# Delta-rule tiles of 128 tokens: two 64-row solves built from pairs of 32-row inverses, in place of four 32-row solves

## The diff under test

In `phase_bi` the inverses are also stored transposed ("turned"). In `phase_cd` a block of 64 rows gets one inverse: its off-diagonal 32x32 part is made from the two 32-row inverses and the gram block between them, by two matmuls for each head and half (`cross`, then `fold`), each evacuated by ScalarE. A tile then has two 64-row solves and one carry. The inverses are loaded into the two halves of a wider, zeroed tile by four DMAs a tile, and half of the turned ones by two more. Three tensors of the gate go from two buffers to one, and the order table has new numbers.

```diff
@@ more_scratch
-              "inverse": (tokens // P, P // CUT * 4 * CUT * CUT)}
+              "inverse": (tokens // P, P // CUT * 4 * CUT * CUT),
+              "turned": (tokens // P, P // CUT * 4 * CUT * CUT)}
@@ phase_bi, sync
                     sp.dma_start(sets_v["inverse"][g], T[:, g].rearrange("p a b -> p (a b)"))\
                       .then_inc(S["inverse_stored"], 16)
+                    sp.wait_ge(S["turned_ready"], g + 1)
+                    sp.dma_start(sets_v["turned"][g], turned[:, g].rearrange("p a b -> p (a b)"))\
+                      .then_inc(S["inverse_stored"], 16)
@@ phase_bi, vector
                 if n % TURNS == TURNS - 1:
                     ins.then_inc(S["inverse_ready"], 1)
+                    dve.wait_ge(S["inverse_ready"], g + 1)
+                    dve.tensor_copy(turned[:, g], T[:, g].rearrange("p a b -> p b a")).then_inc(S["turned_ready"], 1)
@@ the order table
-CD_SHARES = [("load", 0.01), ("keys", 0.01), ("load_src", 4.107), ("turn_qk", 3.266), ("gram", 0.01), ("kS", 4.226),
-            ("solve0", 1.618), ("carry1", 1.35), ("solve1", 1.744), ("carry2", 2.211), ("solve2", 1.651),
-            ("carry3", 2.426), ("solve3", 2.18), ("o", 0.01), ("dS", 1.409), ("stats", 0.01),
...
-CD_DEPTH, CD_LEAD, CD_SKEW = 7.037, 0.265, 0.044
+CD_SHARES = [("load", 0.01), ("keys", 0.01), ("load_src", 4.92), ("turn_qk", 2.542), ("gram", 0.04), ("cross", 1.2),
+            ("fold", 1.558), ("kS", 0.687), ("solve0", 1.7), ("carry1", 1.881), ("solve1", 1.7),
+            ("o", 0.079), ("dS", 0.99), ("stats", 0.19), ("l2", 7.0), ("turn_x", 1.6), ("base", 2.21),
...
+CD_DEPTH, CD_LEAD, CD_SKEW = 7.2, 0, 0.04
@@ phase_cd
+    HALF = 2 * CUT
+    HALVES = P // HALF
-    LOADS = 5 * 16
+    LOADS = (4 + 3 * HALVES) * 16
...
-        inverse = slots("inverse", [P, H, CUT], QKS)
+        inverse = slots("inverse", [P, H, 2, CUT], QKS)
+        forward = slots("forward", [P, H, CUT], QKS)
+        cross = slots("cross", [P, H, CUT], 2)
-        xT = slots("xT", [P, C, LANES, P], 2)
+        xT = slots("xT", [P, C, LANES, P], 1)
-        statsT = slots("statsT", [P, LANES, P], 2)
+        statsT = slots("statsT", [P, LANES, P], 1)
-        base_x = slots("base_x", [P, C, BOTH], 2)
+        base_x = slots("base_x", [P, C, BOTH], 1)
@@ phase_cd, sync: load(s)
+                if s == 0:
+                    sp.wait_ge(made, 1)
...
-                sp.dma_start(inverse[s % SLOTS][:], inverse_v[lane_of[s]][tile_of[s]]).then_inc(x_in[s % QKS], 16)
+                whole, other = inverse_v[lane_of[s]][tile_of[s]], turned_v[lane_of[s]][tile_of[s]]
+                for half in range(HALVES):
+                    for odd in range(2):
+                        rows = slice(half * HALF + odd * CUT, half * HALF + (odd + 1) * CUT)
+                        sp.dma_start(inverse[s % SLOTS][rows, :, odd], whole[rows]).then_inc(x_in[s % QKS], 16)
+                    rows = slice(half * HALF, half * HALF + CUT)
+                    sp.dma_start(forward[s % SLOTS][rows], other[rows]).then_inc(x_in[s % QKS], 16)
@@ phase_cd, gpsimd
-            for zeros in u_sb[0:2] + stats[0:4]:
+            for zeros in u_sb[0:2] + stats[0:4] + inverse[0:QKS]:
                 pool.memset(zeros[:], 0.0)
@@ phase_cd, scalar
+            def crossed(s):
+                for half in range(HALVES):
+                    rows = slice(half * HALF + CUT, (half + 1) * HALF)
+                    src_ = full(act, s, f"cross{half}")
+                    done_with(act.activation(cross[s % SLOTS][rows].rearrange("p h d -> p (h d)"), src_[rows, 0:H * CUT],
+                                             ACT.Copy), s, f"cross{half}")
+            def folded(s):
+                for half in range(HALVES):
+                    rows = slice(half * HALF, half * HALF + CUT)
+                    src_ = full(act, s, f"fold{half}")
+                    done_with(act.activation(inverse[s % SLOTS][rows, :, 1],
+                                             src_[rows, 0:H * CUT].rearrange("p (h d) -> p h d", h=H), ACT.Copy, scale=-1.0), s, f"fold{half}")
             def solved(b):
-                    rows = slice(b * CUT, (b + 1) * CUT)
+                    rows = slice(b * HALF, (b + 1) * HALF)
@@ phase_cd, tensor
+            def cross_blocks(s):
+                sl = s % SLOTS
+                in_sbuf(pe, s, "G1")
+                dst = [open_bank(s, f"cross{half}", "G0") for half in range(HALVES)]
+                for h in range(H):
+                    for half in range(HALVES):
+                        even, odd = (slice(half * HALF + n * CUT, half * HALF + (n + 1) * CUT) for n in range(2))
+                        ins = pe.matmul(dst[half][odd, h * CUT:(h + 1) * CUT], grams[sl][even, h % 2, h // 2, 0, odd],
+                                        forward[sl][even, h], start=True, stop=True)
...
+            def fold_blocks(s):
...
+                        ins = pe.matmul(dst[half][even, h * CUT:(h + 1) * CUT], cross[sl][odd, h],
+                                        inverse[sl][odd, h, 1], start=True, stop=True)
...
             def solve(b):
-                    sl, rows = s % SLOTS, slice(b * CUT, (b + 1) * CUT)
+                    sl, rows = s % SLOTS, slice(b * HALF, (b + 1) * HALF)
+                    in_sbuf(pe, s, f"fold{b}")
-                        ins = pe.matmul(dst[rows, h * DH:(h + 1) * DH], inverse[sl][rows, h], z[sl][rows, h],
+                        ins = pe.matmul(dst[rows, h * DH:(h + 1) * DH], inverse[sl][rows, h].rearrange("p e j -> p (e j)"), z[sl][rows, h],
             def carry(b):
-                    sl, rows = s % SLOTS, slice(b * CUT, (b + 1) * CUT)
-                    known = slice(0, b * CUT if b < 3 else P)
-                    if b == 1:
-                        in_sbuf(pe, s, "G1")
+                    sl, rows, known = s % SLOTS, slice(b * HALF, (b + 1) * HALF), slice(0, b * HALF)
```

More of the change, by code:

```diff
@@ L1026, in phase_bi @@
     sets_v = {n: scratch[n].rearrange("(g n) (q m) -> g (n q) m", g=SETS, m=SIDE)
-              for n in ("below", "inverse")}
+              for n in ("below", "inverse", "turned")}
     v_v = scratch["v"].rearrange("(n p) (g c) -> g p n c", p=OUTS, c=CH)
@@ L1073, in phase_bi @@
         T = sb("T", [P, SETS, CUT, CUT])
+        turned = sb("turned", [P, SETS, CUT, CUT])
         product = [sb(f"product{g}", [P, SIDE // 2]) for g in range(SETS)]
@@ L1078, in phase_bi @@
         names = ["squares_ready", "ssq_ready", "coef_ready", "kn_ready", "below_ready",
[L1079 removed]
+                 "inverse_ready", "turned_ready", "inverse_stored", "dve_chain", "pool_chain"]
         S = {n: sem(n) for n in names}
@@ L1186, in _ @@
                 sp.wait_ge(coef_stored[m], 16 * STEPS // SLOTS)
-            sp.wait_ge(S["inverse_stored"], 16 * SETS)
+            sp.wait_ge(S["inverse_stored"], 2 * 16 * SETS)
         @block.gpsimd
@@ L1459, in phase_bi @@
     banks.count = plan.uses
-CD_SHARES = [("load", 0.01), ("keys", 0.01), ("load_src", 4.107), ("turn_qk", 3.266), ("gram", 0.01), ("kS", 4.226),
-            ("solve0", 1.618), ("carry1", 1.35), ("solve1", 1.744), ("carry2", 2.211), ("solve2", 1.651),
-            ("carry3", 2.426), ("solve3", 2.18), ("o", 0.01), ("dS", 1.409), ("stats", 0.01),
[L1466 to L1469, removed]
-CD_DEPTH, CD_LEAD, CD_SKEW = 7.037, 0.265, 0.044
+CD_SHARES = [("load", 0.01), ("keys", 0.01), ("load_src", 4.92), ("turn_qk", 2.542), ("gram", 0.04), ("cross", 1.2),
[3 rows of a table added]
+            ("logits", 1.6), ("turn_logits", 1.2), ("softmax", 2.42), ("mix", 1.319), ("rms", 3.009),
+            ("oT", 2.463), ("Wo", 2.52), ("lnC_stats", 1.738), ("lnC", 0.609), ("lnD_stats", 0.09),
+            ("lnD", 11.26)]
+CD_DEPTH, CD_LEAD, CD_SKEW = 7.2, 0, 0.04
 CD_TOGETHER = ("turn_x", "base", "statsT", "pre", "pre1", "pre2", "pre3", "logits",
                "turn_logits", "softmax")
-CD_MOE_LATE, CD_MOE_UP, CD_MOE_DOWN = 0.699, 2.212, 2.051
+CD_MOE_LATE, CD_MOE_UP, CD_MOE_DOWN = 0.655, 2.633, 2.465
 def phase_cd(nc, w, k, scratch, out, out_moe, batches, banks):
@@ L1544, in phase_cd @@
         jobs_of[f"moe_up{j}"] = [f"moe_up{j}"]
-    for b in range(BLOCKS):
+    jobs_of |= {"cross": ["cross0", "cross1"], "fold": ["fold0", "fold1"]}
+    for b in range(HALVES):
         jobs_of |= {f"solve{b}": [f"solve{b}"], f"carry{b}": [f"carry{b}"]}
@@ L1552, in phase_cd @@
     in_v = {n: tiles(scratch[n]) for n in ("xb", "q", "k", "v", "short", "long", "coef")}
-    inverse_v = scratch["inverse"].rearrange("(l t) (h p j) -> l t p h j", l=LANES, h=H, j=CUT)
+    inverse_v, turned_v = (scratch[n].rearrange("(l t) (h p j) -> l t p h j", l=LANES, h=H, j=CUT)
+                           for n in ("inverse", "turned"))
     y_v = tiles(out)
@@ L1734, in load @@
                     sp.wait_ge(bank_full[plan.bank(s - QKS, "qkT")], plan.filled(s - QKS, "qkT"))
-                    last = f"solve{BLOCKS - 1}"
+                    last = f"solve{HALVES - 1}"
```

(31 more changed lines are left out.)

## The program it belongs to

```python
def _delta_chunkwise(q, k, v, beta):        # chunks of 32 tokens
    q = _l2norm(q); k = _l2norm(k)
    v = v * beta[..., None]; kb = k * beta[..., None]
    ...
    A = jnp.where(tri_lo_strict, kb @ jnp.swapaxes(k, -1, -2), 0.0)
    inv = jax.scipy.linalg.solve_triangular(eye + A, eye, lower=True, unit_diagonal=True)
    u = inv @ v
    w = inv @ kb
    def step(S, xs):
        qi, ki, ui, wi = xs
        attn = jnp.where(tri_lo, qi @ jnp.swapaxes(ki, -1, -2), 0.0)
        u_i = ui - wi @ S
        o = qi @ S + attn @ u_i
        return (S + jnp.swapaxes(ki, -1, -2) @ u_i, o)
```

## The kernel as it stood

| what | us |
|---|---|
| time, median of 3 runs (lowest to highest) | 984.76 (979.66 to 1018.21) |
| the profiled execution's own time | 981.29 |
| span of its slowest core | 979.2 |
| TensorE matmul busy in the span | 778.3 (79%) |
| TensorE weight loads busy | 644.4 (66%) |
| VectorE busy | 577.6 (59%) |
| ScalarE busy | 387.8 (40%) |
| GpSimd busy | 321.7 (33%) |
| first solve starts, last solve starts | 571.0, 872.6 |

### One profiled run, no edit

How to read it: one execution, slowest core, us unless ns; L and a number is a source line. 1 busy time by engine, 2 the same in 40 slices (tenths; PEclk the granted TensorE clock), 3 DMA queues, 4 the chain that set the end, 5 groups by cost and what they waited for, 6 DMA issues and landing times. The chain is left out here.

```text
span 979.2 us, 16754 instructions; the slowest of 8 cores (971.5 to 979.2 us)
## 1 busy us (share of the span) xinstructions
PE 778.3 (79%) x6088; PEld 644.4 (66%) x6088; DVE 577.6 (59%) x1777; ACT 387.8 (40%) x855; POOL 321.7 (33%) x499
## 2 busy tenths in 40 slices
PE   3597999989998885548875079888799989987776
PEld 2476877878787764437764057766677767766665
DVE  0478378786786853633357626568667686583510
ACT  1242354635544443326432012434365354554430
POOL 2022131221221221016540102155664666556530
PEclk9599899999999997767577555659699999988978
DMA  6200001010101100178885977301130321000000
GB/s 152 74 1 1 23 1 46 20 44 11 45 11 33 45 11 32 43 177 173 161 144 85 134 174 217 71 1 38 45 82 2 82 61 33 12 12 11 11 22 11
DMA packets 127584, 57.70 MB, mean 59 GB/s; under 512 B 88784, under 2 KB 126480, under 8 KB 127248
## 3 DMA queue, kind: packets, MB, share of 16 engines
q1 hardware_dynamic: 127504, 56.63, 25.0%
HBM read 38.69 MB, written 17.92 MB: 58 GB/s over the span
## 5 line engine op out<-in xcount | busy, mean ns | idle before, releaser
L409 POOL TENSOR_TENSOR a_shift<-a_mean_var,a_eps 128x2 f32<-128x2 f32 x32 | 6.6, 206 | 295.0 <-DVE a_mean_var L673 295.0
L690 DVE SCALAR_TENSOR_TENSOR a_cv<-a_raw,a_taps,a_cv 128x256 f32<-128x256 f32 x144 | 68.1, 544 | 7.5 <-ACT a_cv L556 6.7
L1781 POOL TENSOR_TENSOR c_stats<-c_l2sq,half 128x16 f32<-128x16 f32 x16 | 46.7, 2922 | 74.8 <-DVE c_l2sq L2058 74.8
L2347 PE MATMUL c_bank<-c_moe_xT,c_moe_w 128*128 128x256 f32 x256 | 63.4, 400 | 1.3 <-ACT c_moe_xT L1940 1.3
L770 PE MATMUL a_bank<-a_w,a_hidden 128*128 128x256 f32 x256 | 57.4, 382 | 3.1 <-ACT a_hidden L538 3.1
L2364 PE MATMUL c_bank<-c_moe_w,c_moe_hidden 128*128 128x256 f32 x256 | 59.8, 385 | 0.0
L883 PE MATMUL a_bank<-a_turned,a_w 128*128 128x256 f32 x256 | 57.0, 381 | 1.3 <-ACT a_turned L494 1.3
L1870 ACT ACTIVATE c_u<-c_bank 32x256 f32<-32x256 f32 x64 | 24.0, 375 | 83.5 <-PE c_bank L2254 82.8
L770 PEld LDWEIGHTS a_bank<-a_w,a_hidden 128*128 128x128 f32 x256 | 48.0, 190 | 12.3 <-ACT a_hidden L538 6.1
L2347 PEld LDWEIGHTS c_bank<-c_moe_xT,c_moe_w 128*128 128x128 f32 x256 | 49.7, 200 | 9.3 <-ACT c_moe_xT L1940 1.6
L883 PEld LDWEIGHTS a_bank<-a_turned,a_w 128*128 128x128 f32 x256 | 48.0, 190 | 8.1 <-ACT a_turned L494 1.8
(11 more groups left out here) (301 smaller groups left out, 1963.0 us busy)
## 6 DMA issues: line engine op xcount, KB each, us to landing
c_moe_w<-in_moe_w SPq DMA_DIRECT2D x2, 2048.0 KB, 13.8
a_x<-in_x SPq DMA_DIRECT2D x8, 256.0 KB, 4.5
a_w<-in_w SPq DMA_DIRECT2D x2, 1024.0 KB, 10.6
scratch_xb<-a_xb SPq DMA_DIRECT2D x8, 256.0 KB, 2.1
scratch_q<-a_qkv_rows SPq DMA_DIRECT2D x8, 256.0 KB, 2.8
scratch_k<-a_qkv_rows SPq DMA_DIRECT2D x8, 256.0 KB, 2.7
scratch_v<-a_qkv_rows SPq DMA_DIRECT2D x8, 256.0 KB, 2.9
i_qk<-scratch_q SPq DMA_DIRECT2D x16, 128.0 KB, 4.6
```

The lines of the kernel that those rows point to most:

```text
L690: ins = dve.scalar_tensor_tensor(cv[s][:, n, c], raw[s][:, n, c, j:j + TOK], taps[:, n, c, j:j + 1], cv[s][:, n, c], ALU.mult, ALU.add)
L1781: pool.tensor_tensor(stats[s % SLOTS][:, :, 0, :, 3], l2sq[s % SLOTS][:].rearrange("p (s h) -> p h s", s=SRC), k["half"][:].rearrange("p ( ...
L2347: ins = pe.matmul(dst[:, n * TOK:(n + 1) * TOK], moe_w1[:, ch, m * P:(m + 1) * P], moe_xT[:, ch], start=(ch == 0), stop=(ch == C - 1))
```

## Forecast, written ahead of the run

The prediction took TensorE's instruction stream to set the last stage's pace: 982 us, less 20 net on TensorE, less 8 in the fill, plus 6 at the start, gives 960 us, with 938 to 982 us for 8 in 10.

## Timing with the edit

Slower: a run takes 6.7% more time than it did.

The changed kernel takes 1051.65 us (median of 4 runs, 1047.57 to 1074.16), the kernel before took 986.09 us beside it (median of 4 runs, 979.66 to 1018.21). The ratio is 1.067, with a 95% interval of 1.058 to 1.077: slower by 65.6 us, where 960 us was forecast and 938 to 982 us was the range. The profiled execution took 1047.57 us.

What follows compares the result with a forecast made beforehand.

Steps and rivals of the forecast that it cites:

- TensorE's instruction stream sets the pace: Last stage, 600 to 900 us: TensorE, busy 85 to 94 of each 100 us, is the limit; 20 us less work there.
- Both have room: Last stage: VectorE loses 32 of 48 subtractions (13 us), ScalarE swaps 32 wide evacuations for 64 narrow; neither limits.
- The sizes on TensorE: Last stage: 40 us of solves and carries leave, cross and fold add 20 us (bounds 7 and 41); net 20 less.
- 8 us back in the fill: Filling of the last stage, where TensorE waits for the recurrence: the shorter chain of solves gives back 8 us.
- The start: Turned copy and store, ten loads a tile, memsets, and cross and fold ahead of the first solve: 6 us added.
- The strongest way to the other side: Cross and fold cost 81 ns a record (41 us), small loads delay the start 15 us: about 990 us.

## Review

### Why the prediction was wrong

**Main cause.** The kernel became slower because of the new static order that came with the new operations, and to about a quarter (17.2 of 67.3 us) because of two of them, cross and fold. All of the loss is in the last stage, `phase_cd`. With every operation of the change kept and the order of the kernel before put back, the new operations spread so that two tiles' recurrences overlap on TensorE, the stage took 438.1 us in place of 486.7; before the change it took 419.4. So the order carries 48.6 of the 67.3 us, and the whole kernel was then 2.2% slower than before (1.7% to 2.7%) and not 6.7%. The traces show where the order acts. From the exponent of a pair of tiles to its output rows it took 32.1 us before, 38.1 us in the new order and 32.6 us in the restored one; from there, through the store and the next loads, which stand behind it, to the next pair's exponent 8.2, 9.6 and 9.3 us. In the new order TensorE also stands for 47.6 us ahead of the solves, against 8.6 before and 5.5 in the restored order, but that wait is not the loss by itself: with the recurrence spread out in the new order it was 1.4 us, and the stage was longer still. The old work in the new order, its four solves and three carries squeezed into the room of two and one, took 16% longer than before. Whether the gate's three tensors with one buffer in place of two add to the loss in the new order was not tried; in the restored order they are single too.

**The step that failed: "TensorE's instruction stream sets the pace", so 20 us less of it are 20 us less of time.** TensorE was busy for 85 to 94 of each 100 us in the stage, and the prediction read that as the limit. It was not. With cross and fold left out as well, in the restored order, TensorE was busy for 319.6 us of the stage in place of 357.6 before the change, and the stage took 420.9 us in place of 419.4; the mean distance from one pair of tiles to the next was 40.05 us in place of 40.08. A high busy share did not show how much of the time would fall with it. By the traces a loop through all engines sets the distance: exponent, softmax, mixing, projection, output rows, their store, the loads behind it, the keys, and behind these on GpSimd the next exponent. Without cross and fold its first part, to the output rows, is 1.2 us shorter a turn than before (30.9 against 32.1), and its second, with ten loads a tile in place of five, 1.7 us longer (9.9 against 8.2). The little that the loop gained in its first part it lost again in its second. TensorE spent the rest standing, 34.2 us of it behind ScalarE's mixing, which waits for the softmax (11.2 us before). That the loop sets the pace is read from its waits; no run shortened it alone. The Trainium skill ("Perfetto Trace Analysis", section "Optimization Strategies") says: "When the matmul engine is idle waiting for other engines to finish their work, optimize those engines that are blocking the critical path to keep the matmul engine going." The trace agrees with the second half of that: what blocks the chain is what counts. TensorE's idle time alone would mislead as its busy time did. It went from 61.8 to 120.6 us with the change, but it was 101.3 us without cross and fold, in a stage as long as before.

**The table was left out of the sum.** The diff changes nearly all of the order table, and the prediction gives it no term, as if each engine would find its work ready as before. In a fixed order an engine that waits holds up all that stands behind. At 705 us the carry's subtraction stood on VectorE behind a softmax that waited 9.6 us for GpSimd, and TensorE's solve behind that. With softmax and exponent moved behind the subtraction, the wait at the solves fell from 47.6 to 21.2 us and 29.9 us appeared one step later, behind ScalarE's mixing, which needs the same softmax; the stage was 487.0 us, unchanged. With both moved further away it was 485.2. So the softmax, the obvious suspect in the timeline, is not the cause by itself. In the restored order, standing a tile's recurrence close together as the change does cost 25.0 us of stage; in the new order, loosening it alone cost 36 to 44 us more. No entry that was moved explains the loss by itself.

**"Both have room" on VectorE and ScalarE** was true of their busy time (223 and 194 of 487 us) and beside the point: what counted was which operation stood first in their queue.

**The sizes on TensorE were about right.** Forecast was 40 us off and 20 on; measured, solves and carries fell from 76.7 to 41.0 us (35.7 off; each 64x64 solve group was a little dearer, 27.6 us against 24.7 assumed, and the carries 13.4 against 11.8), and cross and fold took 17.3 us (34 ns a record, 40 assumed). Net 18.4 us less, forecast 20. But the freed time did not stay free: the untouched matmuls of the stage took 27 us more, and the mean clock granted fell from 0.83 to 0.76 of full speed; that is a larger share of the stage at the lower of its two levels, 1.2 GHz in place of 2.4. The expert MLP's first matmul went from 400 to 429 ns. In the restored order the clock was 0.81 and the untouched matmuls took 5 us more than before, so this too came with the order. Why the clock was lower stays open. The Trainium skill ("TensorE: Matmul & The Clock Gate", section "Part 1: The HAM clock gate") says that the gate goes by how busy the engine has been recently. Over a whole stage that does not show here: TensorE was idle for 15% of it at a clock of 0.83 before and for 25% at 0.76 after, but for 24% at 0.83 without cross and fold, and for 27% at 0.81 with the old order and the recurrence close together.

**"8 us back in the fill" did not come.** The prediction counted on the shorter chain of solves. But cross and fold are two matmul steps and two copies ahead of the first solve, and they lengthen the chain of each tile: in the restored order TensorE waited 17.4 us at cross for the masked grams, the first exponent came 97.4 us into the stage (86.4 before), and leaving both out took 17.2 us off the stage and brought it to 87.0. These 17.2 us are nearly all that the order does not explain (18.7 us). For them the prediction had counted only their busy time.

**The start** was forecast at 6 us and measured at 8.2: the first solve starts 19.4 us after the first memset, against 11.2. But without cross and fold it still started 15.9 us after, and the stage was as long as before. GpSimd's keys waited 29.9 us in all for the loads of the inverses, against 19.2. The ten loads were priced only here; with them every turn's way from the output rows to the next exponent was 1.1 to 1.7 us longer too. The middle stage, for whose turned copies part of the 6 us was meant, ended at the same time.

**The strongest way to the other side** was looked for in the same place, the price of a record (990 us), and so missed the size as well: the records were cheap and the kernel took 1051.65 us.

### What to carry to other kernels

Where engines work through a fixed order, treat a changed order as a term of its own, larger perhaps than the work that changed: here the same operations took 486.7 or 438.1 us of stage by their order alone. Before you turn freed busy time into time, trace the loop from one tile to the next through all engines, the stores and loads too: here 38 us less on an engine that was busy 85% of the stage, with five more loads a tile beside it, gained nothing. A loop can be closed by order alone: here an exponent stood behind keys that it does not use, and these behind a load that stood behind a store. And when an engine's wait is moved away, look for it on the engine behind it before you count it as won; 29.9 us came back one step later here.

### What the runs showed of the hardware

- Small matmuls overlap, and how much differs: 34 ns of busy time for each 32x32 record of cross and fold, which alternate between two quadrants (8.7 us for 256), against 81 ns for the 32-row solves of one quadrant before (41.3 us for 512) and 108 ns for a 64x64 one (27.6 us for 256), though one record alone lasts 215 to 266 ns in all three. Cross and fold also have 32 columns where the solves have 64; no run separates the two.
- ScalarE loaded its tables 24 times in the stage at 1283 ns (30.8 us) where it had done so 8 times before (10.3 us), with the same functions: the new order puts the gate's activations between those of the expert MLP. With the old order put back it was 8 again. What they cost no run separates.
- The same untouched matmuls took 27 us more at a mean clock of 0.76 than at 0.83. More idle time need not bring the lower clock: 101.3 us of it in a stage of 420.9 went with 0.83.
- A load takes about 0.47 us of SyncE's queue, for 6 KB as for 16: ten for a tile in place of five are, as an estimate from that, some 2.4 us more until the last one is issued.
